# A mixture's down product with tokens on partitions, and its gate applied from rows spread by DMA

### What is the reference?

```python
# x: (8, 256, 128) float32; mod = (silu(c) @ wmod), six rows of 128 per sample
gb = (2 * (gb >= 0) - 1) * maximum(abs(gb), 0.25)      # (8, 1, 128): one row per sample
x = x + ga * attention_stack(layernorm(x) * (1 + ca) + sa)   # 8 layers
h = layernorm(x) * (1 + cb) + sb
g = einsum('nh,ehf->enf', h, gate_w)                   # 8 routed experts, F = 128
u = einsum('nh,ehf->enf', h, up_w)
y = einsum('enf,efh->enh', silu(g) * u, down_w)
routed = einsum('enh,ne->nh', y, combine)              # top 2 of 8 by softmax score
shared = silu(h @ shared_gate_w) * (h @ shared_up_w) @ shared_down_w   # F = 256
x = x + gb * (shared + routed)
```

### Which lines change?

The down product swaps its operands: the tokens' product `sc` is now the stationary operand, in four tiles of 128 tokens, and the down weights move, so `ps_y` holds tokens on partitions. The gate rows are repeated over partitions, turned by one transpose, and spread by eight DMAs to `gate_rows`. VectorE multiplies `ps_y` with them and adds the residual; ScalarE's scaling, `yf` and the transposes of `yf` are gone.

```diff
-        yf = sb("yf", [P, G])
+        gw, gwt = sb("gw", [P, P // NB, NB]), sb("gwt", [P, D])
+        gate_rows = sb("gate_rows", [P, NB, D])
...
+            sp.wait_ge(gwt_ready, 1)
+            for b in range(NB):
+                sp.dma_start(gate_rows[:, b, :], gwt[b::NB, :].unsqueeze(1).to_broadcast([P // NB, NB, D])).then_inc(
+                    ld_gates[b], 16)
...
+            def down_tiles(i, js):
+                u = i % U
+                for j in js:
+                    mm = nc.tensor.matmul(ps_y[:, j * P:(j + 1) * P], sc[i % 3][:, j * P:(j + 1) * P], wu[:, u, 2, :],
+                                          start=(u == 0 and j == 0), stop=(u == U - 1 and j == T - 1))
+                return mm
+
             def down(i):
                 c, u = divmod(i, U)
                 if u == 0 and c:
-                    pe.wait_ge(yf_ready, HB * c)
+                    pe.wait_ge(yt_ready, HB * c)
...
-                mm = nc.tensor.matmul(ps_y[:], wu[:, u, 2, :], sc[i % 3][:], start=(u == 0), stop=(u == U - 1))
-                mm.then_inc(down_mm, 1)
+                down_tiles(i, range(T)).then_inc(down_mm, 1)
+
+            def gates_to_tm():
+                pe.wait_ge(gw_ready, 1)
+                pe.wait_ge(cst_ready, 1)
+                nc.tensor.transpose(ps_v[:, 0:P], gw[:].rearrange("p r b -> p (r b)"), ident[:]).then_inc(gw_mm, 1)
...
-                if u == 4 and c:
-                    result_to_tm(c - 1)
+                if i == 4:
+                    gates_to_tm()
...
-            def mixture_sum(c):
...
+            def gates_copied():
+                act.wait_ge(gw_mm, 1)
+                nc.scalar.activation(gwt[:], ps_v[:, 0:P], ACT.Copy).then_inc(gwt_ready, 1)
...
+            def gated(c, h, rows):
+
+                b = c * HB + h
+                dve.wait_ge(ld_gates[b], 16)
+                nc.vector.tensor_tensor(ot[c % 2][:, rows, :], tiles(ps_y)[:, rows, :],
+                                        gate_rows[:, b, :].unsqueeze(1).to_broadcast([P, T // 2, D]),
+                                        ALU.mult).then_inc(yt_ready, 1)
...
+            def gated_sum(c):
+                dve.wait_ge(down_mm, (c + 1) * U)
...
+                for h in range(HB):
+                    gated(c, h, result_rows(h))
+
             def result(c):
-                dve.wait_ge(out_tm, c + 1)
...
-                nc.vector.tensor_tensor(ot[c % 2][:], tiles(ps_q), x0[:, c], ALU.add).then_inc(ot_ready, 1)
+                dve.wait_ge(yt_ready, HB * (c + 1))
+                nc.vector.tensor_tensor(ot[c % 2][:], ot[c % 2][:], x0[:, c], ALU.add).then_inc(ot_ready, 1)
...
+            def gates_repeated():
+                dve.wait_ge(gates_done, 1)
+                nc.vector.tensor_copy(gw[:], gt[:, 1, :].unsqueeze(1).to_broadcast([P, P // NB, NB])).then_inc(gw_ready, 1)
...
                     nc.vector.tensor_tensor(su[i % 2][:], spread[e], sg[i % 2][:], ALU.mult).then_inc(su_ready, 1)
+                    if u == 2:
+                        gated_sum(c - 1)
...
             dve.wait_ge(stored[1], 16)
-            for h, result_bank in enumerate((ps_q, ps_v)):
-                dve.wait_ge(out_tm, CH + h)
...
+            dve.wait_ge(down_mm, CH * U)
+            for h in range(HB):
+                gated(CH - 1, h, result_rows(h))
+                dve.wait_ge(yt_ready, HB * (CH - 1) + h + 1)
+                nc.vector.tensor_tensor(ot[1][:, result_rows(h), :], ot[1][:, result_rows(h), :],
+                                        x0[:, CH - 1, result_rows(h), :], ALU.add).then_inc(ot_ready, 1)
```

More of the change, by code:

```diff
@@ L161, in adaln_block @@
         ld_spread = [sem(f"ld_spread{e}") for e in range(E)]
-        yf_ready, out_tm, ot_ready = sem("yf_ready"), sem("out_tm"), sem("ot_ready")
+        yt_ready, ot_ready = sem("yt_ready"), sem("ot_ready")
+        gw_ready, gw_mm, gwt_ready = sem("gw_ready"), sem("gw_mm"), sem("gwt_ready")
+        ld_gates = [sem(f"ld_gates{b}") for b in range(NB)]
         stored = [sem(f"stored{i}") for i in range(2)]
@@ L509, in norm_to_fm @@
                     pe.wait_ge(cst_ready, c)
+                if c == 1:
+                    pe.wait_ge(gwt_ready, 1)
                 if c == 2:
@@ L610, in broadcast @@
                                  start=True, stop=True).then_inc(bc_mm, 1)
[L612 to L618, removed]
             def scores_0():
@@ L666, in _ @@
                 pe.wait_ge(sc_ready, CH * E + h)
-                mm = nc.tensor.matmul(half(ps_y, h), wu[:, U - 1, 2, :], half(sc[(CH * U - 1) % 3], h),
-                                      start=False, stop=(h == HB - 1))
+                mm = down_tiles(CH * U - 1, range(h * T // 2, (h + 1) * T // 2))
             mm.then_inc(down_mm, 1)
[L670 to L679, removed]
         @block.scalar
@@ L885, in _ @@
                     weights(c)
-                if u == 1 and c:
-                    mixture_sum(c - 1)
+                if i == 4:
+                    gates_copied()
                 if u == 7 and c + 2 < CH:
@@ L891, in _ @@
                     exponentials(n)
[L892 to L896, removed]
             act.wait_ge(ot_ready, CH + 1)
@@ L1264, in route_weights, with result_rows, result @@
                                         ALU.subtract).then_inc(cs_ready, 1)
-            def result(c):
-                dve.wait_ge(out_tm, c + 1)
+            def gated(c, h, rows):
[4 more added lines that the diff above has]
+                                        ALU.mult).then_inc(yt_ready, 1)
+            def result_rows(h):
+                return slice(h * T // 2, (h + 1) * T // 2)
+            def gated_sum(c):
+                dve.wait_ge(down_mm, (c + 1) * U)
                 if c >= 2:
                     dve.wait_ge(stored[c % 2], 16 * (c // 2))
-                nc.vector.tensor_tensor(ot[c % 2][:], tiles(ps_q), x0[:, c], ALU.add).then_inc(ot_ready, 1)
+                for h in range(HB):
+                    gated(c, h, result_rows(h))
+            def result(c):
+                dve.wait_ge(yt_ready, HB * (c + 1))
[3 more added lines that the diff above has]
+                nc.vector.tensor_copy(gw[:], gt[:, 1, :].unsqueeze(1).to_broadcast([P, P // NB, NB])).then_inc(gw_ready, 1)
             def select_rounded():
@@ L1276, in select_rounded @@
                 nc.vector.tensor_copy(sel[0:2 * E, :], sel32[0:2 * E, :]).then_inc(moe_consts, 1)
+                gates_repeated()
             def residual_0():
@@ L1346, in _ @@
             dve.wait_ge(stored[1], 16)
-            for h, result_bank in enumerate((ps_q, ps_v)):
-                dve.wait_ge(out_tm, CH + h)
-                part = slice(h * T // 2, (h + 1) * T // 2)
-                nc.vector.tensor_tensor(ot[1][:, part, :], tiles(result_bank)[:, part, :], x0[:, CH - 1, part, :],
-                                        ALU.add).then_inc(ot_ready, 1)
+            dve.wait_ge(down_mm, CH * U)
[4 more added lines that the diff above has]
+                                        x0[:, CH - 1, result_rows(h), :], ALU.add).then_inc(ot_ready, 1)
 def kernel(**inputs):
```

### What does the profiler show before the change?

One profiled execution on the slowest core, in us unless ns is written; L12 is line 12 of the kernel. 1 busy time (PEld: TensorE's weight loads), 2 busy tenths in 40 slices (PEclk: granted clock), 3 DMA queues, 4 the chain that ended last, 5 costly groups with the idle time before them and its releaser, 6 DMA issues.

```text
span 518.1 us, 7999 instructions
## 1 busy us (share of the span) xinstructions
PE 502.8 (97%) x1933; PEld 299.1 (58%) x1933; DVE 423.4 (82%) x1624; ACT 384.7 (74%) x570; POOL 247.1 (48%) x291
## 2 busy tenths in 40 slices
PE   8789999999999999999999999999989999999997
PEld 6345555555555556555555555555555566666664
DVE  5888888988898888888888888898887656876754
ACT  4768888888888888888888888888887753545332
POOL 3445555566556566655556655566655530201000
PEclk9999999999999999999999999999999999999999
DMA  8200010001000000100010001000000000707070
GB/s 246 95 16 1 7 41 15 0 5 41 15 5 20 20 15 5 40 16 0 5 41 15 5 0 41 15 5 20 20 1 1 2 0 13 171 0 184 1 184 20
DMA packets 19527, 17.51 MB, mean 34 GB/s; under 512 B 8605, under 2 KB 14237, under 8 KB 19509
## 3 DMA queue, kind: packets, MB, share of 16 engines
q1 hardware_dynamic: 18644, 16.58, 12.4%
q10 hardware_dynamic: 864, 0.73, 0.4%
HBM read 9.96 MB, written 1.05 MB: 21 GB/s over the span
## 4 chain that ended last, share of the span: by engine, by line
PE 87%; DVE 5%; POOL 3%; issue 2%; ACT 2%; DMA 1%; DVEq 0%; POOLq 0%
PE bank L442 19%; PE bank L433 15%; PE bank L308 12%; PE bank L598 7%; PE bank L455 6%; PE bank L430 5%; PE bank L350 4%; PE bank L355 4%; PE bank L351 4%; PE bank L558 3%; PE bank L557 3%; PE bank L556 3%; DVE hf L1042 1%; PE bank L554 1%; DVE stI L1006 1%
## 5 line engine op out<-in xcount | busy, mean ns | idle before, releaser
L442 PE MATMUL bank<-hid,wf 128*128 128x512 f32 x256 | 120.2, 592 | 0.0
L915 POOL TENSOR_TENSOR rsD<-veD,c_half 128x4 f32<-128x4 f32 x32 | 37.8, 1180 | 118.0 <-DVE veD L1023 118.0
L433 PE MATMUL bank<-x,wf 128*128 128x512 f32 x192 | 93.0, 593 | 0.0
L758 ACT ACTIVATE hid<-bank,vbf 128x512 f32<-128x512 f32 x128 | 77.6, 693 | 1.9 <-PE bank L433 1.9
L442 PEld LDWEIGHTS bank<-hid,wf 128*128 128x128 f32 x256 | 46.1, 190 | 46.6 <-issue 31.3
L433 PEld LDWEIGHTS bank<-x,wf 128*128 128x128 f32 x192 | 35.0, 189 | 33.3 <-issue 16.3
L1113 DVE TENSOR_SCALAR x<-bank,vln 128x256 f32<-128x256 f32 x64 | 31.9, 540 | 23.8 <-PE bank L308 23.8
L1042 DVE TENSOR_SCALAR xhB<-bank,meanB,rsB 128x128 f32<-128x128 f32 x128 | 43.7, 404 | 9.2 <-POOL rsB L915 9.2
L1042 DVE TENSOR_SCALAR xhD<-bank,meanD,rsD 128x128 f32<-128x128 f32 x128 | 43.7, 404 | 7.2 <-POOL rsD L915 2.9
L728 ACT ACTIVATE g<-bank,vbf 128x512 f32<-128x512 f32 x31 | 21.4, 690 | 35.8 <-PE bank L442 35.8
L308 PEld LDWEIGHTS bank<-ident,y 128*128 128x128 f32 x256 | 29.5, 140 | 26.3 <-POOL y L935 12.9
(11 more groups left out here) (175 smaller groups left out, 1087.9 us busy)
## 6 DMA issues: line engine op xcount, KB each, us to landing
wf<-in_w_f SPq DMA_DIRECT2D x16, 256.0 KB, 2.6
hid<-kv_full SPq DMA_DIRECT2D x12, 256.0 KB, 4.2
x<-kv_full SPq DMA_DIRECT2D x9, 256.0 KB, 5.0
wu<-in_w_unit SPq DMA_DIRECT2D x10, 192.0 KB
wqkv<-in_w_qkv SPq DMA_DIRECT2D x7, 192.0 KB, 2.3
x<-in_x SPq DMA_DIRECT2D x4, 256.0 KB, 5.5
qk<-kv_full SPq DMA_DIRECT2D x3, 256.0 KB, 4.9
out<-ot SPq DMA_DIRECT2D x3, 256.0 KB, 2.2
```

The costliest lines, as they stand in the source:

```text
L433: mm = nc.tensor.matmul(ps_ff[j][:], wf1[:, j * P:(j + 1) * P], x2[(c - 2) % CH][:], start=True, stop=True)
L442: mm = nc.tensor.matmul(ps_f0[:], wf2[:, j, :], hid[:, j, :], start=(j == 0), stop=(j == FJ - 1))
L758: nc.scalar.activation(hid[:, j, :], ps_ff[j][:], ACT.Gelu_apprx_tanh, bias=vbf1[:, j:j + 1]).then_inc(h_ready, 1)
L915: nc.gpsimd.tensor_tensor(rs[buf(k, n)][:], ve[buf(k, n)][:], c_half[:], ALU.pow).then_inc(rstd_ready[k], 1)
```

### What were the times without the change?

| | |
|---|---|
| median of 3 runs | 519.76 us (519.69 to 519.83) |
| the profiled execution's own time | 519.92 us |
| its span in the profile | 518.1 us |
| TensorE matmul busy | 502.8 us (97%) |
| VectorE busy | 423.4 us (82%) |
| ScalarE busy | 384.7 us (74%) |
| GpSimd busy | 247.1 us (48%) |
| granted TensorE clock | 1.0, all 40 slices at 9 tenths or more |
| share of TensorE in the chain that ended last | 87% |

### Did it help?

The kernel now needs 0.91% more time.

| | before | after |
|---|---|---|
| median | 519.80 us (519.69 to 519.87, 6 runs) | 524.58 us (524.48 to 525.7, 6 runs) |
| the profiled execution's own time | 519.92 us | 525.7 us |
| its span | 518.1 us | 523.8 us |
| ratio of after to before | | 1.0091 (95% interval 1.0081 to 1.0101) |

The kernel became 4.8 us slower; 523.9 us had been forecast. The profiled execution of after is also its slowest: between 28 and 32 us, long before the mixture, its granted clock was 0.62 against 1.00 in the profile of before, and it reached the first down product 0.88 us later (416.15 against 415.27 us). The other five executions took 524.48 to 524.69 us, so that 0.88 us is no part of the result.

The account below looks back on a forecast made before the run. The prediction took TensorE to bound the mixture stage. Its terms summed as 519.76 + 0.6 (down products) - 1.3 (transposes) + 0.1 (gate transpose) + 4.85 (waits) - 0.15 (tail) = 523.9 us, range 521.2 to 526.6 us.

Parts of the forecast that it names:

- The wait at each chunk's first down product: Chunk borders: the down product waits until VectorE has read the bank; 1.5 us lost in two chunks, 1.85 in chunk 1, +4.85 us.
- The down product's own time: TensorE: a down product as four tiles takes about 0.87 us against 0.86; with some friction +0.6 us over 40.
- The transposes of the sum in three chunks: TensorE: four transposes (0.44 us) removed in each of three chunks, -1.3 us.
- One gate transpose: TensorE: the one transpose of the gate adds 0.1 us.
- The tail: Kernel's end, last down product to last VectorE operation: four dependent half operations give 1.7 us instead of 1.85, -0.15 us.
- The rival by which the change would have ended faster: Chunk borders: VectorE reads in time, small tiles run at 0.79 us; about 515.7 us, or 518.4 with pace unchanged; faster 0.07.

### Why was the prediction right, and where its terms were off?

The kernel took 524.58 us (before: 519.80 us) where 523.9 us had been forecast, in the range of 521.2 to 526.6 us. The main cause of the 4.8 us is the hand-over of the bank `ps_y` at the three chunk borders: its reader moved from ScalarE, which had read it in time (TensorE had no wait at the down product before), to a place on VectorE behind a multiply that itself waits for the new chunk's third gate product. TensorE, which bounds this stage, stood idle and its first down product came 1.9, 1.5 and 1.5 us later. It is shown from two sides: with the two half multiplies moved ahead of it, to the head of VectorE's work for that unit, and nothing else changed, the kernel took 519.45 us; with a second bank for the sum and VectorE's order untouched, it took 520.32 us. In the same session the kernel before took 519.94 us.

Step by step, where a step time is the time from one down product's start to the next one's start:

- **The wait at each chunk's first down product, forecast 1.85 + 1.5 + 1.5 = 4.85 us.** Right. Against the kernel before with only its down product cut into tiles, the first down product of chunks 1, 2 and 3 came 1.93, 1.53 and 1.54 us later after its forerunner, 5.0 us. What the forecast left out: after each wait the first weight load has nothing to hide behind. The first of the product's eight rows, which starts together with its load, is 0.38 us long, against 0.27 us where there was no wait, and the next down product came another 0.1 us later (2.40 against 2.30 us for the first), 0.3 us in all.
- **The down product's own time, forecast 40 times about 0.015 us, 0.6 us.** Right in kind, too small: the kernel before with only its down product cut into tiles took 521.21 against 519.94 us, 1.3 us, or 0.03 us a product (0.89 against 0.86 us in the chain). The forecast took the pace of eight transposes, 0.87 us, for the eight instructions of a down product's four tiles, plus 0.005 us of friction.
- **The transposes of the sum in three chunks, forecast -1.3 us.** After the change each of the three step times in which they stood is indeed 0.43 to 0.44 us shorter than in the kernel before with its down product cut into tiles. But it was counted as a gain that holds by itself, and that is not so: with the transposes taken out of the kernel before, only 0.88 us came back (519.06 against 519.94 us), since in chunk 2 TensorE then waited for the next chunk's norm. The changed kernel gets all three, and so does the one with the half multiplies moved ahead. That hangs on the order around: in the first, TensorE was held up anyway; in the second, GpSimd's bias operation for that norm took 0.20 us, against 0.73 us in the kernel before without the transposes (below). This is read from the timelines and was not tested by itself.
- **One gate transpose, 0.1 us.** Right: the step time with it was 3.07 us, against 2.97 us in the kernel before with its down product cut into tiles.
- **The tail, -0.15 us.** Right: by the timelines, 1.77 us pass from the end of the last down product to the end of VectorE's last operation (519.76 to 521.53), 1.86 us before (513.98 to 515.84), 0.1 us less.
- **Missing from the sum: -0.36 us.** The step time to the 29th down product, in chunk 2, was 3.13 us before and 2.77 us after. Before, VectorE began that chunk's last expert multiply 0.44 us after its activation had ended; in the kernel with the half multiplies moved ahead, 0.08 us after; the routing weights behind it, and TensorE's transposes of them, came later by as much. None of the waits in its code explains it by the trace: what it waits for was there before, and GpSimd did nothing at that time. One thing differs: in the three kernels with the gap (the one before, with its down product cut into tiles, and with its transposes taken out), an 8 KB load of instructions on DMA queue 14 starts 0.7 to 0.9 us after that multiply, in the other three 0.8 to 1.0 us before it. Whether that has to do with the gap was not tested, and its cause is open.

The sum of the measured terms: 5.0 + 0.3 + 1.1 (tiles, up to the 38th product) - 1.3 + 0.1 - 0.36 = 4.84 us, where the profiles show 100.77 - 95.96 = 4.81 us from the first to the 38th down product, and the medians 4.78 us for the whole kernel. The forecast's 4.1 us above the kernel before came near because its sizes that were too small (0.3 us of refill, 0.7 us of tiles, with the waits 0.15 us) and the term it lacked (-0.36 us) partly cancel; that the misses of single terms went both ways is luck.

The rival by which the change would have ended faster had VectorE reading the bank in time and a down product at 0.79 us. Neither happened: the reads came late, and a down product took 0.89 us. With the half multiplies moved ahead VectorE does read in time, and the kernel took 519.45 us, where that rival put 518.4 us for an unchanged pace of the product; the tiles' 1.3 us, less the 0.36 us above, make most of the difference. So even without its waits the change is about even with the kernel before (ratio 0.9996, 0.9987 to 1.0006): 1.3 us of transposes and 0.36 us go, 1.3 us of tile pace and 0.1 us come.

### What carries over to other kernels?

When an engine takes over the read that frees a PSUM bank, ask what stands ahead of that read in its order, and whether that depends on work of the very engine that waits for the bank: here three pairs of multiplies, 0.75 us each, cost 5 us for standing behind work that needs the new chunk's gate product. A saving on the bounding engine is only as large as the room up to the next thing it waits for; list those waits and their slack (with four transposes of 0.44 us taken out, only 0.03 us came back in one chunk). Splitting a 512-wide product into four with the operands swapped cost 0.03 us a product (0.89 against 0.86 us) while each weight load hid behind the columns of the tile before; over 40 products that is 1.3 us, as much as the transposes had been worth.

### What did the runs show of the hardware?

- Float32 weight loads and 128 columns run side by side. In a down product of four tiles a load's row shows 190 ns and a product's 275 ns, yet eight of each take 0.89 us, 111 ns a pair. The Trainium skill ("TensorE: Matmul & The Clock Gate", section "LDWEIGHTS (loading the stationary operand)") puts a load at P/1.2 ns for P columns, 107 ns for 128 as an estimate. The measured pace is a little quicker: the four score products, eight instructions with only 8 columns each, take 0.79 us, 99 ns for one with its load, and the measurement decides. An instruction with 512 columns takes 0.43 us here, so 128 columns would take 0.11 us (an estimate from that row). One behind the other, load and columns would need about 0.2 us; the 111 ns measured are half of it.
- GpSimd was held until an instruction of VectorE had ended. The 128x4 bias operation of the norm, in the timelines of before and of the kernel with the half multiplies moved ahead (GpSimd's row, then VectorE's at that time):

```profile
474.40 0.72 POOL L963 TENSOR_TENSOR nbias<-meanF,rsF 128x4 f32<-128x4 f32 x1
...
474.38 0.69 DVE L1329 TENSOR_TENSOR mk<-hid,ek 128x512 f32<-128x512 f32 x1 [0.25 <-ACT ek L872]
```

```profile
474.47 0.20 POOL L954 TENSOR_TENSOR nbias<-meanF,rsF 128x4 f32<-128x4 f32 x1
...
474.50 0.70 DVE L1343 TENSOR_TENSOR mk<-hid,ek 128x512 f32<-128x512 f32 x1 [0.32 <-ACT ek L868]
```

  When VectorE's multiply of two SBUF tiles began 0.02 us sooner, GpSimd's 0.20 us became 0.72 us and ended 0.05 us after the multiply; when GpSimd was 0.03 us ahead it was not held. In the kernel before without the transposes it was 0.73 us in the same way, and in the kernel with two banks, where GpSimd began 0.36 us behind the multiply (476.10 us), 0.37 us. Beside a VectorE multiply that reads one operand from PSUM and had begun 0.5 us before, it took 0.20 us in all six kernels (419.57 and 420.11 us in the kernel before). The Trainium skill ("SBUF — State Buffer", section "SBUF: two separate sides") has it that a VectorE operation with two SBUF inputs and a GpSimd operation that reads SBUF take a shared pair of ports as a lock: whichever starts first has it for its whole instruction, and the other is blocked. Where VectorE was first, the traces agree. Where GpSimd was first, VectorE's multiply still took 0.70 us against 0.69 us, so no such hold is seen in that direction. No run here moved this pair alone.
- The granted clock fell once, to 0.60 to 0.63 as the mean from 28 to 32 us, in three of six profiles (the kernel after, the one with two banks, the one before without transposes), and stayed at 1.00 there in the other three, though all six execute the same instructions up to that point; 1.00 is the level of 2.4 GHz, and the mean lies between the two levels, near that of 1.2 GHz. TensorE was busy for 3.27 of the 4 us in both cases. Those three profiled executions took 0.9 to 1.1 us more than their kernels' medians (525.7 against 524.58, 521.24 against 520.32, 520.19 against 519.06), so a profile may differ from its median by a stage far from the change.
